# Four and six picked tiles per iteration in place of five and seven, and float32r scattering in the first layer of a graph network

### Which function is being tuned?

```python
h = relu(layernorm(x))
# layer 0: mean of an edge network, then a node network
m = relu(concat([h[src], edge_attr_16]) @ w1a + b1a) @ w1b + b1b
agg = segment_sum(m, dst) / maximum(count(dst), 1)
x = x + relu(concat([h, agg]) @ w2a + b2a) @ w2b + b2b
h = relu(layernorm(x))
# layer 1: edge features are added to the gathered row
x = x + (1 + eps) * h + segment_sum(relu(h[src] + edge_attr_32), dst)
```

### Which lines change?

One pick is taken out of each iteration of either layer: tile 4 of slot 3 is no longer picked in the first layer (five to four), and tile 3 of slot 3 no longer in the second (seven to six). Such a tile is gathered like the others, since `tiles_in` counts the tiles that are not picked. In the first layer the sum of row and edge term now lands in the bank of the edge product; VectorE splits it into a high and a low part, ScalarE rectifies both parts into float32r summands, and the scatter multiplies two float32r parts per tile. A buffer of gathered rows is given back after the addition, not after the ReLU. The `messages` tile is kept for the second layer only, and the one-hots and summands of the first layer alternate between two buffers. An iteration's row of sources has six entries in place of seven.

```diff
 PICK_TABLE = (Pick(0, 4, 1, 0), Pick(1, 4, 2, 1), Pick(1, 3, 0, 5), Pick(2, 4, 3, 2), Pick(3, 4, 4, 3),
-              Pick(3, 3, 5, 6), Pick(4, 4, 6, 4))
+              Pick(4, 4, 5, 4))
+UNPICKED_SLOT = 3
...
-LAYER_PICKS = ((tuple(pick for pick in PICK_TABLE if pick.tile == TILES - 1),) * 2,
+LAYER_PICKS = ((tuple(pick for pick in PICK_TABLE if pick.tile == TILES - 1 and pick.slot != UNPICKED_SLOT),) * 2,
                (PICK_TABLE, PICK_TABLE))
...
+                summand_pairs = sb("summand_pairs", [P, 2, TILES, SUMS + H1], F32R, scope=scope)
+                onehot_pairs = sb("onehot_pairs", [P, 2, TILES, WINDOW], F32R, scope=scope)
+                high_rows = split_flat[:, 0:2 * chunk_cols].rearrange("p (s c) -> p s c", s=2)
+                low_rows = split_flat[:, 2 * chunk_cols:3 * chunk_cols]
...
+            def summands(k, t, turn):
+                if layer:
+                    return (message_parts[:, k, t, :],)
+                of_tile = summand_pairs[:, pair(k, turn), t, :]
+                high, low_rest = of_tile[:, 0:SUMS], of_tile[:, SUMS:SUMS + H1]
+                return (low_rest, high) if t else (high, low_rest)
...
                     def gathers(k, turn, first=False):
-                        if layer == 0:
-                            pool.wait_ge(rectified, chunks_before(turn) + (k + 1))
-                        elif not first:
+                        if not first:
                             pool.wait_ge(added, chunks_before(turn) + (k + 1))
...
                         for t in range(TILES):
-                            last = nc.tensor.matmul(bank[window_home(k, turn)][0:summands, 0:WINDOW],
-                                                    summand(k, t), onehot[k][:, t, :],
-                                                    start=(t == 0), stop=(t == TILES - 1))
+                            parts = summands(k, t, turn)
+                            for n, part in enumerate(parts):
+                                last = nc.tensor.matmul(bank[window_home(k, turn)][0:part.shape[1], 0:WINDOW],
+                                                        part, onehot(k, turn)[:, t, :], start=(t == 0 and n == 0),
+                                                        stop=(t == TILES - 1 and n == len(parts) - 1))
...
                     def rectify(k, turn):
+                        act.wait_ge(rows_split, chunks_before(turn) + (k + 1))
                         if layer:
...
                         else:
-                            act.wait_ge(added, chunks_before(turn) + (k + SLOTS + 1))
-                            tiles = tiles_in(k, odd(turn))
-                            nc.scalar.activation(message[k][:, TILES - 1, 0:row],
-                                                 bank[edge_home[k]][:, (TILES - 1) * H1:TILES * H1], ACT.Relu)
-                            nc.scalar.activation(message[k][:, 0:tiles, 0:row], gathered_rows(k, row)[:, 0:tiles, :],
-                                                 ACT.Relu).then_inc(rectified, 1)
+                            act.wait_ge(windows, chunks_before(turn) + (k + SLOTS - 1))
+                            to = summand_pairs[:, pair(k, turn), :, :]
+                            high = high_rows[:, pair(k, turn), :].rearrange("p (t n) -> p t n", n=H1)
+                            nc.scalar.activation(to[:, :, 0:H1], high, ACT.Relu)
+                            nc.scalar.activation(to[:, :, SUMS:SUMS + H1],
+                                                 low_rows.rearrange("p (t n) -> p t n", n=H1), ACT.Relu
+                                                 ).then_inc(rectified, 1)
...
-                        total = rows if layer == 0 else row_sums(k, turn)
+                        total = other if layer == 0 else row_sums(k, turn)
...
                     def split_rows(k, turn):
-                        rows = row_sums(k, turn)
-                        high, low_rest = message[k][:, :, 0:D], message[k][:, :, D:2 * D]
+                        if layer == 0:
+                            rows = bank[edge_home[k]][:, 0:chunk_cols]
+                            high, low_rest = high_rows[:, pair(k, turn), :], low_rows
+                        else:
+                            rows = row_sums(k, turn)
+                            high, low_rest = message[k][:, :, 0:D], message[k][:, :, D:2 * D]
...
                             add_edges(k, turn)
-                            if layer:
-                                split_rows(k, turn)
+                            split_rows(k, turn)
```

More of the change, by code:

```diff
@@ L204, in gnn_kernel @@
         gathered = [sb(f"gathered{k}", [P, TILES, H1]) for k in range(SLOTS)]
-        messages = sb("messages", [P, SLOTS * TILES, SUMS])
-        message = [messages[:, k * TILES:(k + 1) * TILES, :] for k in range(SLOTS)]
         owner_in = sb("owner_in", [P, PICK_ROWS, P])
@@ L585, in _ @@
                     nc.gpsimd.memset(sums[:, SCRATCH:SUM_COLS], 0.0).then_inc(tail_fills, 1)
-                    for k in range(SLOTS):
-                        nc.gpsimd.memset(message[k][:, :, H1:SUMS], 1.0).then_inc(tail_fills, 1)
-                    pool.wait_ge(tail_fills, 2 + SLOTS)
+                    pool.wait_ge(tail_fills, 2)
                     def add_self_bias(g):
@@ L659, in list_picks @@
                         nc.vector.tensor_copy(by_place[:, :, SLOTS:PICK_ROWS],
-                                              sources_by_iter[:, :, 1:4:2, TILES - 2]).then_inc(division, 1)
+                                              sources_by_iter[:, :, 1:2, TILES - 2]).then_inc(division, 1)
                     def divide():
@@ L704, in _ @@
                     nc.vector.memset(edges[64:PICK_ROW, :, 0:P], 1.0)
+                    nc.vector.memset(edges[PICK_ROW:P, :, 0:P], 0.0)
                     dve.wait_ge(counted, 2)
@@ L748, in _, with sum_near_windows @@
                     nc.vector.memset(sums[:, 0:SCRATCH_EDGES], 0.0)
-        def sum_near_windows(layer, scope):
+        placed_cols = 2 * PITCH * D
+        near_flat = hidden[:, :, :].rearrange("p b f -> p (b f)")[:, placed_cols:]
+        base_all = near_flat[:, 0:CHUNKS]
+        split_flat = near_flat[:, CHUNKS:]
+        def sum_near_windows(layer, scope, messages=None):
             width, row, table = (SUMS, H1, projected_rows) if layer == 0 else (2 * D, D, hidden_rows)
@@ L782, in sum_near_windows @@
             if layer == 0:
+                counts_set = sem("counts_set")
                 bound_steps = sem("bound_steps")
@@ L788, in sum_near_windows @@
                 w_mean_copied = sem("w_mean_copied")
+            rows_masked = sem(f"rows_masked{layer}")
+            rows_split = sem(f"rows_split{layer}")
             if layer:
@@ L795, in sum_near_windows @@
                 stored = sem("stored")
-                rows_masked = sem("rows_masked")
-                rows_split = sem("rows_split")
                 joined_high = sem("joined_high")
+                message = [messages[:, k * TILES:(k + 1) * TILES, :] for k in range(SLOTS)]
                 message_parts = sb("message_parts", [P, SLOTS, TILES, SUMMANDS], F32R, scope=scope)
@@ L802, in sum_near_windows @@
             owner_hot = sb(f"owner_hot{layer}", [P, PIECES * PICKS[1] * P], F32R, scope=scope)
-            hot_cols, placed_cols = SLOTS * TILES * WINDOW, 2 * PITCH * D
+            placed_flat = hidden[:, :, :].rearrange("p b f -> p (b f)")[:, 0:placed_cols]
             if layer == 0:
[L807 to L816, removed]
+                chunk_cols = TILES * H1
+                summand_pairs = sb("summand_pairs", [P, 2, TILES, SUMS + H1], F32R, scope=scope)
+                onehot_pairs = sb("onehot_pairs", [P, 2, TILES, WINDOW], F32R, scope=scope)
+                high_rows = split_flat[:, 0:2 * chunk_cols].rearrange("p (s c) -> p s c", s=2)
+                low_rows = split_flat[:, 2 * chunk_cols:3 * chunk_cols]
             owner_homes = [owner_in] if layer == 0 else [owner_in, hidden[:, :, :].rearrange("p b f -> p (b f)")[
@@ L848, in sum_near_windows, with pair, onehot @@
                 pick_home = [5 + n % 2 for n in range(ROUND)]
-                wide_home = [0, 1, 2, 0, 1] * 2
+                wide_home = [n % 3 for n in range(ROUND)]
             else:
                 LOOK, SELECT = 2, 1
-                pick_home = [0, 1, 2, 5, 6, 0, 1, 2, 5, 6, 0, 1, 2, 5]
+                pick_home = [0, 1, 2, 5, 0, 1, 2, 5, 0, 1, 2, 6]
                 ROW_BANK = 7
             window_banks = (3, 4)
-            summands = width if layer == 0 else SUMMANDS
-            def summand(k, t):
-                return message[k][:, t, 0:width] if layer == 0 else message_parts[:, k, t, :]
+            def pair(k, turn):
+                return (odd(turn) + k) % 2
+            def onehot(k, turn):
+                return onehot_pairs[:, pair(k, turn), :, :] if layer == 0 else onehot_r[:, k, :, :]
+            def summands(k, t, turn):
[4 more added lines that the diff above has]
```

(32 more changed lines are left out.)

### What does the profiler show before the change?

The page is one execution under the profiler, slowest core; times in us unless marked ns, Lnnn a source line. Parts: engine busy times, 40 slices in busy tenths (PEclk is TensorE's granted clock), DMA queues, the critical chain, the costliest instruction groups (busy, mean ns, idle before and its releaser), DMA issues. The chain is left out here.

```text
span 6137.0 us, 107195 instructions
## 1 busy us (share of the span) xinstructions
PE 5891.7 (96%) x32834; PEld 5060.9 (82%) x32835; DVE 3766.5 (61%) x9176; ACT 4364.6 (71%) x8711; POOL 4588.0 (75%) x4859
## 2 busy tenths in 40 slices
PE   7999999999999999999988999999999999999998
PEld 6887777777777777777777888888888888888887
DVE  6544444444444444444457777777777777777777
ACT  6766666666666666666656777777777777777776
POOL 6777777777777777777766777777777777777777
PEclk9999999999999999999998999999999999999999
DMA  4222222222222222222221222222222222222221
GB/s 124 67 65 66 67 66 66 65 65 65 67 67 67 65 65 65 65 67 67 67 49 46 53 53 53 47 53 53 53 50 50 53 53 52 48 53 53 53 50 44
DMA packets 331462, 367.43 MB, mean 60 GB/s; under 512 B 87161, under 2 KB 256536, under 8 KB 331166
## 3 DMA queue, kind: packets, MB, share of 16 engines
q0 software_dynamic: 152000, 160.05, 14.7%
q1 hardware_dynamic: 46276, 130.67, 6.7%
q10 hardware_dynamic: 133146, 76.25, 4.5%
HBM read 358.17 MB, written 8.46 MB: 60 GB/s over the span
## 5 line engine op out<-in xcount | busy, mean ns | idle before, releaser
L1036 PE MATMUL bank<-part_high,owner_hot 125*128 125x448 f32 (+1 forms) x10500 | 4002.2, 381 | 142.3 <-ACT owner_hot L1147 141.6
L1036 PE MATMUL bank<-part_low,owner_hot 125*128 125x448 f32 (+1 forms) x10500 | 3894.6, 371 | 0.0
L1007 POOL DMA_INDIRECT gathered<-projected_rows,indices x2500 | 2359.5, 944 | 768.0 <-issue 702.4
L1007 POOL DMA_INDIRECT gathered<-hidden_rows,indices x2250 | 2144.4, 953 | 695.9 <-issue 609.0
L1036 PEld LDWEIGHTS bank<-part_high,owner_hot 125*128 125x128 f32 x10500 | 1978.2, 188 | 356.5 <-ACT owner_hot L1147 156.0
L1036 PEld LDWEIGHTS bank<-part_low,owner_hot 125*128 125x128 f32 x10500 | 1977.0, 188 | 198.0 <-issue 0.2
L1142 ACT ACTIVATE owner_hot<-owner_in,minus_piece 125x256 fp32r<-125x256 f32 (+2 forms) x3948 | 1591.7, 484 | 36.6 <-PE bank L1036 10.9
L1147 ACT ACTIVATE owner_hot<-owner_hot 125x1792 fp32r<-125x1792 f32 (+1 forms) x750 | 1275.9, 1701 | 23.8
L1311 DVE TENSOR_TENSOR gathered<-gathered,bank 128x384 f32<-128x384 f32 x625 | 346.0, 554 | 1340.2 <-DMA gathered<-projected_rows,indices 1279.7
L1276 DVE SCALAR_TENSOR_TENSOR hidden<-window_f,places_now,bank 128x512 f32<-128x512 f32 x1500 | 1102.1, 735 | 102.2 <-PE bank L1036 102.0
L1165 ACT ACTIVATE messages<-bank 128x96 f32<-128x96 f32 x625 | 157.0, 251 | 932.0 <-DVE gathered L1311 925.5
(11 more groups left out here) (129 smaller groups left out, 2515.9 us busy)
## 6 DMA issues: line engine op xcount, KB each, us to landing
owner_in<-owner_rows SPq DMA_DIRECT2D x188, 448.0 KB
edges<-in_edge ACTq DMA_DIRECT2D x124, 400.0 KB
gathered<-projected_rows,indices POOLq DMA_INDIRECT x2500
gathered<-hidden_rows,indices POOLq DMA_INDIRECT x2250, 2.4
hidden<-owner_rows SPq DMA_DIRECT2D x62, 448.0 KB, 3.6
edges<-in_edge ACTq DMA_DIRECT2D x124, 200.0 KB
projected_rows<-projected SPq DMA_DIRECT2D x25, 168.0 KB
sources<-in_src_cols SPq DMA_DIRECT2D x1, 1562.5 KB, 7.2
```

The costliest lines, as they stand in the source:

```text
L1007: pool.indirect_dma_start(gathered_rows(k, row)[:, t, :], None, table, bass.IndirectOffsetOnAxis(ap=index(k, odd(turn))[:, t:t + 1], axis= ...
L1036: last = nc.tensor.matmul(bank[pick_home[home]][:, 0:PITCH * D].rearrange("p (f b) -> p f b", b=PITCH)[:, :, 0:rows.shape[2]], pick_hot(pi ...
```

### How long did it take before?

| | before |
|---|---|
| median of 3 runs | 6153.36 us (6151.66 to 6154.28) |
| profiled execution, its own time | 6139.3 us |
| its span | 6137.0 us |
| TensorE matmul busy | 5891.7 us (96%) |
| VectorE busy | 3766.5 us (61%) |
| ScalarE busy | 4364.6 us (71%) |
| GpSimd busy | 4588.0 us (75%) |
| granted TensorE clock, mean | 0.992 |

### What was expected?

Both loops were taken as bound where TensorE and GpSimd meet, with GpSimd setting the pace. Added gathers, +156 and +157 us, gave +313 us or 6466 us; with some more for a longer chain, 6470 us, between 6400 and 6570 us.

### Did it help?

Change in run time: +5.2%.

The kernel went from 6151.9 us to 6473.62 us (medians, 6472.12 to 6476.15 after), a ratio of 1.0523 with a 95% interval from 1.0511 to 1.0534. The profiled execution after took 6459.52 us, with a span of 6457.5 us, 320.5 us over the span before.

What follows compares the result with a forecast made beforehand.

Steps and rivals of the forecast that it cites:

- GpSimd has no slack: Both loops: gathers follow each other every 1.247 and 1.256 us, busy time plus gap, though GpSimd's busy share reads 75%.
- The sum: Both layers: 125 more gathers each, +156 us in the first and +157 us in the second, together +313 us, or 6466 us.
- TensorE's saving: Either layer: 14 matmuls fewer an iteration, 2.9 to 3.0 us, not on the path once GpSimd sets the pace.
- VectorE and ScalarE stay below GpSimd's load: First layer: the split adds work to VectorE, busy 487 us of 1000, and some to ScalarE; both stay below GpSimd.
- The allowance: Some more time on top of 6466 us for a longer chain through split and ReLU, giving 6470 us.
- The rival named: Both layers: waits for TensorE's picks space the gathers; 2.9 us less an iteration, about 5430 us; chance of faster 0.07.

### Why was the prediction right?

The main cause is one more indirect gather per iteration on a GpSimd that already issued one every 1.25 us without a pause. The old float32 scatter kept and only the pick exchanged for a gather in each layer, the kernel took 6440.83 us, 1.0503 of the time before, against 1.0523 for the whole change. With one gather in each iteration left out of that kernel, so that there were 20 and 18 again with four and six picks and the old scatter, it took 6135.06 us, a ratio of 1.0001. TensorE's work is the same in these two kernels, so neither its amount nor its lower granted clock is the cause.

- That GpSimd has no slack although it reads 75% busy: right. The busy time leaves out 0.30 us of issue before each gather; 0.944 and 0.30 make the 1.247 us at which the gathers follow each other. The first iteration's gathers, which wait for no other engine once they have begun, run at this step too.
- The sum, 125 gathers at 1.247 us and 125 at 1.256 us, 313 us: right to some 3%. The loops grew by 156.9 and 165.0 us, together 321.9 us, and the span by 320.5 us. The second layer's excess of 8 us goes with a mean gather of 958 ns against 953 ns; with the old scatter of the first layer it was 951 ns, and that loop took 2984.6 us, not 3002.2. The means differ by long gathers: 335 of 2375 took over 0.96 us after, 219 of 2250 before, 240 of 2375 with the old scatter, and all but a few (319, 214 and 239) overlap the run of five VectorE operations on a chunk (add, the two of the split, sums, one-hots). Not every gather that overlaps them is long, and why it happened more often after the change is open.
- That TensorE's saving is off the path: right. Its matmuls were busy 302.8 us less, and the time came back as waits: in the second layer it waited 135.9 us of 1000 for the ReLU, 12.3 us before. Its granted clock fell from 1.00 to 0.89 in the first layer, with no price in the time there: 1000 us still held 801 gathers, 802 before, and none of the 801 came more than 0.32 us after the one before it had ended.
- That VectorE and ScalarE stay below GpSimd's load: right for this change, but nearer than I saw. With the picks of before, the split of the first layer's rows into two parts for the float32r scatter raised VectorE from 487 to 752 us of 1000 and the kernel took 1.0001 of the time before. With the changed kernel's four picks and one of its 21 gathers left out, the first layer stopped at 26.0 us an iteration, where 24.9 us was GpSimd's own. There the clock dropped to 0.50 in stretches after TensorE had waited for one-hots, and gathers waited up to 1.6 us for TensorE's picks; filling TensorE's gap with unused matmuls (clock 0.98) or taking away the split (clock 0.94) each restored 3120 to 3125 us. So far as measured, the lower clock and the split act together in this limit; no run has the old scatter at a clock of 0.89, and how a slow stretch reaches the gathers is argued, not shown. That busy shares stay below one is therefore not enough: the waits run through TensorE, VectorE and ScalarE, none of which is full.
- The allowance of some 4 us (6466 to 6470 us) for a longer chain through split and ReLU: not borne out. With the split and the picks of before the ratio was 1.0001, which leaves some 6 us either way open, but the first layer of the changed kernel took 3277.0 us with the split and 3276.1 us without it. That the forecast came nearer than the sum is luck: the excess lies in the second layer's gathers.
- The rival named, that the gathers are spaced by their waits for TensorE's picks, with 5430 us: it did not come true. With one pick an iteration removed the step between gathers did not shrink. In the second layer, with all of TensorE's work of the changed kernel kept, one gather fewer brought the loop from 3002.2 to 2830.0 us and a second one to 2673.5 us.

The Trainium skill, on the page "Perfetto Trace Analysis", section "DMA Instruction — SWDGE (GPSIMD)", says that the profiled record of a DMA issued by GpSimd ends when the last descriptor is written, not when the data have moved. The trace agrees in that the record ends first: 0.94 us for the instruction, 2.4 us from issue to landing. The same page, section "Identifying the Most-Contended Engine", takes GpSimd's occupancy as "a fair measure of how close you are to roofline". This case's trace differs: at 75% occupancy GpSimd was the limit in both loops, and one more gather per iteration cost its full 1.25 us.

### What carries over to other kernels?

Count an engine's instructions per microsecond beside its busy share: here equal instructions followed each other at one step, whichever releaser was named and even where there was nothing to wait for, and that engine was full; what is moved to it is paid at the step, not at the busy time. When work is traded between two engines that both look nearly full, price the trade on the one that receives it. And before counting on a saving from taking work off the limiting engine, look for the next limit: here an emptier TensorE was granted a lower clock, and with one gather fewer a limit at 26.0 us an iteration came to the front that had been hidden under GpSimd's 26.2 us.

### What did the runs show of the hardware?

The issue gap before an indirect gather was 0.30 us at the start of the kernel, where the gathers had nothing to wait for, and in both loops, with the instruction at 0.944 us by the median in every kernel of this study but one (0.947 us with the split alone). Less work for TensorE slowed what was left of it: with one pick fewer an iteration the granted clock of the first layer was 0.89 to 0.94 in place of 1.00, and 16 unused matmuls an iteration, in the kernel with one gather fewer, brought it from 0.89 to 0.98 and the kernel from 6268.14 to 6141.16 us.
